# Second attention: the key scores made twice, the second time with tokens on the partitions

## The chip, the cores and the metric

The kernel runs on one core of one Trainium2 chip. The metric is device time in microseconds (us) of one launch; lower is better. The core has a matrix engine (PE; its weight loads are listed apart as PEld), a vector engine (DVE), a scalar engine (ACT), a general engine (POOL) and a queue engine that starts transfers (SP). They run side by side and meet only at semaphores. Results of PE land in PSUM, eight banks of 128 partitions by 512 words of 32 bits; everything else lies in SBUF, 128 partitions wide.

## The reference, cut to what matters

4 x 1024 tokens of 256 numbers go through a linear attention, a mixture of experts, a second attention and the experts again. The change touches the second attention only, which works on landmarks: the 1024 queries and keys of a sequence are averaged in runs of 16 to 64 landmark queries and 64 landmark keys.

```
q, k, v = split(layernorm(x) @ Wqkv + bqkv)          # 16 heads of 16 numbers
q_l, k_l = mean over 16 tokens of q, k               # 64 landmarks per head
attn1 = softmax(q   @ k_l.T)                         # 1024 x 64
attn2 = softmax(q_l @ k_l.T)                         # 64 x 64
attn3 = softmax(q_l @ k.T)                           # 64 x 1024
out   = attn1 @ (pinv(attn2) @ (attn3 @ v))          # pinv: 6 rounds of 3 products
x     = x + out @ Wout + bout                        # then the router of the experts
```

The change concerns `attn3 @ v`, and in passing the scores of `attn2`.

## The kernel before

All of the second attention is one program (`nystrom_attention`, from line 1065). A batch is one of the four sequences: 8 tiles (BT) of 128 tokens. The 256 numbers of a token are two halves (KD) of 128, 8 heads each; two neighbouring heads make a pair, 8 pairs (PR) in all, whose landmarks (2 x 64) fill 128 partitions. Every engine walks the same written order (`batches`), batch by batch:

1. `project` makes q, k (transposed, numbers on the partitions) and v of the batch; for batches after the first it is spread over the inverse of the batch before.
2. `pairs` makes attn2 and attn3 @ v. This is the stage that changes. While it begins, the last three steps of `rows` of the batch before (called tail 0 to 2 in `body`) are still woven in.
3. `inverse` runs the 6 rounds for attn2, on all 8 pairs at once.
4. `rows` makes attn1, the output and the router logits, one token tile per step; `routing` picks the experts of the batch before during the next `pairs`.

Inside `pairs` of the kernel before, one step is one pair, and three pairs are in flight:

- "open": DVE spreads the landmark queries into `q_blk`, zero outside their own head (L1623), so that a 128-row product keeps the heads apart. "landmarks": PE makes the scores of attn2 for all pairs (L1420), DVE subtracts their maximum (L1629, L1631), ACT takes the exponential (L1325).
- PE makes 128 x 1024 scores of a pair in two banks (L1446); DVE takes the maximum along the 1024 keys (L1655) and multiplies it by the scale (L1658); ACT takes the exponential with that maximum as bias and gathers the sum (L1334).
- PE turns the exponentials, eight 128 x 128 transposes into banks 4 and 5 (L1472); ACT evicts one half (L1341), DVE the other (L1663), into `e3T` with tokens on the partitions.
- PE multiplies `e3T` by v, eight products that accumulate over the token tiles (L1459), 32 columns per pair in bank 6.
- "close": PE transposes attn2 (L1428), DVE divides `attn3 @ v` by the sums into `pw` (L1643, L1644), and the inverse starts on PE (L1498).

The order of a step on PE is scores of pair n, values of pair n-2, transposes of pair n-1. All numbers are 32-bit floats. Two of the programs further up use only a part of the matrix engine per product: the linear attention (L342, L352, L362) puts four products side by side by giving each a slice of 32 rows, of 32 columns or of both.

```
for s in range(BT):
    ins = pe.matmul(bank[6][:, 32 * pr:32 * pr + 32], e3T[:, u, s, :], v[:, s, 32 * pr:32 * pr + 32],
                    start=(s == 0), stop=(s == BT - 1))
```

Of the kernel before, what the change touches and what calls it, by code (L numbers as in the profile page):

```python
# [10 lines left out]
ALU = mybir.AluOpType  # L11
# [4 lines left out]
P = 128  # L16
# [6 lines left out]
C_HEAD8 = 256  # L23
C_BLOCK = 264
# [13 lines left out]
def constants(batch_tiles, tiles):  # L38
# [7 lines left out]
    c[:, C_BLOCK:C_BLOCK + 272] = p // 16 == (np.arange(272) // 17 % 8)[None, :]  # L46
# [1018 lines left out]
def nystrom_attention(nc, core, wqkT, wvT, woT, bqk, bv, bo, rwT, rb):  # L1065
# [16 lines left out]
    with ExitStack() as stack:  # L1082
# [18 lines left out]
        v = B.sb("n_v", [P, BT, 256])  # L1101
        q_sum = B.sb("n_q_sum", [P, KD, 64])
        k_sum = B.sb("n_k_sum", [P, KD, 64])
        q_blk = B.sb("n_q_blk", [P, KD, 8, 64])
        k_blk = B.sb("n_k_blk", [P, KD, 8, 64])
        e3 = B.sb("n_e3", [P, 2, BT * P])
        e3T = B.sb("n_e3T", [P, 2, BT, P])
        max3 = B.sb("n_max3", [P, PR])
        neg3 = B.sb("n_neg3", [P, PR])
        sum3 = B.sb("n_sum3", [P, PR])  # L1110
# [25 lines left out]
                 "q_moved q_blk_ready k_blk_ready s2_psum s2_chain s2_shifted e2_ready k_ready kT_psum kT_ready "  # L1136
                 "s3_psum s3_chain neg3_ready e3_ready e3T_psum e3Ta_ready e3Tb_ready b3_psum b3_chain w_ready "
# [33 lines left out]
        def batches(eng, project, pairs, inverse, rows):  # L1171
# [7 lines left out]
            def body(b, more):  # L1179
                pairs(b, "open")  # L1180
                tail(b - 1, 0)
                if eng is nc.tensor:
                    pairs(b, "landmarks")
                    pairs(b, 0)
                    tail(b - 1, 1)
                else:

                    tail(b - 1, 1)
                    pairs(b, 0)
                    pairs(b, "landmarks")  # L1190
# [4 lines left out]
                if more:  # L1195
                    stages(0, project, b + 1)
                pairs(b, PR)
                if more:
                    stages(1, project, b + 1)
# [3 lines left out]
                pairs(b, PR + 1)  # L1203
# [18 lines left out]
        with nc.Block() as block:  # L1222
# [21 lines left out]
            def _(pool):  # L1244

                pool.memset(z_blk[:, :, :], 0.0).then_inc(S["made"], 1)
                pool.wait_ge(S["made"], 1)
# [52 lines left out]
            def _(act):  # L1300
                act.wait_ge(S["loaded"], 16 * 8)
                act.wait_ge(S["made"], 3)

                def project(b, t, stage):
# [6 lines left out]
                    if stage == "qk":  # L1311
                        act.wait_ge(S["qk_psum"], i + 1)
                        if t == 0:

                            at_least(act, S["q_moved"], b)
                            at_least(act, S["s3_psum"], PR * b)
# [5 lines left out]
                def pairs(b, step):  # L1322
# [3 lines left out]
                    elif isinstance(step, int):  # L1326
                        if step == 5 and not first(b):
                            routing.exponentials(act, b - 1)
                        if step < PR:
                            n = PR * b + step  # L1330
                            act.wait_ge(S["neg3_ready"], n + 1)

                            at_least(act, S["e3T_psum"], 2 * (PR * b + max(step - 1, 0)))
                            act.activation(e3[:, step % 2, :].rearrange("p (a s) -> p a s", a=2),  # L1334
                                           psum[:, 2 * (step % 2):2 * (step % 2) + 2, :], ACT.Exp, scale=SIM3,
                                           bias=neg3[:, step:step + 1], accum_out=sum3[:, step:step + 1]).then_inc(S["e3_ready"], 1)
                        if 1 <= step <= PR:
                            n, u = PR * b + step - 1, (step - 1) % 2
                            act.wait_ge(S["e3T_psum"], 2 * n + 1)
                            at_least(act, S["b3_psum"], PR * b + max(step - 2, 0))  # L1340
                            act.activation(e3T[:, u, 0:4, :], bank[4][:, :].rearrange("p (a s) -> p a s", a=4), ACT.Copy).then_inc(S["e3Ta_ready"], 1)  # L1341
# [48 lines left out]
            def _(pe):  # L1390
                pe.wait_ge(S["loaded"], 16 * 8)
                pe.wait_ge(S["made"], 3)
# [23 lines left out]
                def pairs(b, step):  # L1416
                    if step == "landmarks":
                        pe.wait_ge(S["q_blk_ready"], b + 1)
                        for pr in range(PR):
                            ins = pe.matmul(bank[7][:, 64 * pr:64 * pr + 64], q_blk[:, pr // 4, 2 * (pr % 4):2 * (pr % 4) + 2, :],  # L1420
                                            k_sum[:, pr // 4, :], start=True, stop=True)
                        ins.then_inc(S["s2_psum"], 1)
                    if step == "close":
                        pe.wait_ge(S["k_ready"], b + 1)
                        at_least(pe, S["e3Ta_ready"], PR * b + PR)
                        for pr in range(PR):
                            for rows64 in (TOP, LOW):
                                ins = pe.matmul(bank[4][rows64, 64 * pr:64 * pr + 64], pw[rows64, pr, 0:64],  # L1428
                                                ident[rows64, rows64], start=True, stop=True)
                        ins.then_inc(S["kT_psum"], 1)  # L1430
                    if not isinstance(step, int):
                        return
                    if step == 5 and not first(b):

                        pe.wait_ge(S["s2_shifted"], b + 1)
                        routing.count(pe, b - 1, bank[7])
                    if step < PR:
                        n, pr = PR * b + step, step
                        if step == 0:

                            at_least(pe, S["s1_shifted"], 2 * BT * b)
                        else:

# [373 lines left out]
```

## Time and profile before

| | us |
|---|---|
| median of 3 runs (lowest, highest) | 2238.86 (2229.8, 2242.98) |
| the profiled execution | 2226.82 |
| its span, first to last instruction | 2225.0 |
| PE busy in the span | 1927.7 (87%) |
| DVE busy | 1206.1 (54%) |
| ACT busy | 793.7 (36%) |
| PE, scores of attn3 (L1446), 128 records | 65.4 |
| PE, values (L1459), 512 records | 62.8 |
| PE, transposes of exponentials (L1472), 256 records | 38.6 |
| ACT, exponentials of attn3 (L1334), 32 | 35.7 |
| DVE, maxima of attn3 (L1655), 32 | 39.0 |

In the timeline a row is a run of equal instructions: start, length, engine, line, operation, tile of the matrix engine (rows*columns), shape, count, and in brackets how long the engine stood idle before and what ended that. Records of one engine overlap, because their ends are modelled, so the distance between two starts says more than a length. PEclk is the clock granted to PE: 1.00 is 2.4 GHz, half of it 1.2 GHz.

### The profile page before, as it was taken

To read this page: it belongs to the slowest core of one execution; us is meant where nothing else is said; L and a number is where in the kernel's file an instruction comes from. 1 tells how busy PE (TensorE), PEld (TensorE's weight loads), DVE (VectorE), ACT (ScalarE), POOL (GpSimd) and SP (SyncE) were. 2 spreads that over 40 slices of the span, in tenths; PEclk is the share of its full clock that TensorE was granted. 3 is DMA by queue.
4 is the path that set the end of the run, shared out by engine and by line. 5 is a ranking of instruction groups with operands and counts; after the bars stand their busy time and mean duration, and the time that the engine had idled before them with its cause. 6 is when DMAs were issued, how large, how long until landed. Compare 5 with 4: busy or idle time off the path is not lost. (4 is left out here: it accounts for less than half of the span.)

```text
span 2225.0 us, 46798 instructions
## 1 busy us (share of the span) xinstructions
PE 1927.7 (87%) x18632; PEld 1718.6 (77%) x18632; DVE 1206.1 (54%) x3036; ACT 793.7 (36%) x1393; POOL 852.0 (38%) x667
## 2 busy tenths in 40 slices
PE   5888888639999999948988988988981999999998
PEld 4666666439999999936866866866861999999997
DVE  4787777624444444415566566566562544444443
ACT  2222222124445544413232332332231544455443
POOL 1223333446555556511111221221303466555564
PEclk9999999769999999979999999999996999999999
DMA  9400010135344444250000000000101454444442
GB/s 368 197 12 23 33 40 33 52 117 128 100 115 111 124 128 126 62 148 7 2 2 20 21 20 20 21 21 20 41 10 64 127 129 112 104 123 109 128 116 24
DMA packets 108532, 175.61 MB, mean 79 GB/s; under 512 B 13777, under 2 KB 89041, under 8 KB 106321
## 3 DMA queue, kind: packets, MB, share of 16 engines
q1 hardware_dynamic: 79184, 135.32, 18.4%
q0 software_dynamic: 29184, 38.03, 9.0%
q8 instruction: 113, 1.85, 0.4%
q14 instruction: 51, 0.41, 0.1%
HBM read 104.31 MB, written 69.01 MB: 78 GB/s over the span
## 5 line engine op out<-in xcount | busy, mean ns | idle before, releaser
L955 PE MATMUL psum<-g_e_w_high,g_e_hT_high 128*128 128x256 f32 x640 | 182.8, 286 | 7.9 <-DVE g_e_y L1057 4.0
L955 PE MATMUL psum<-f_e_w_high,f_e_hT_high 128*128 128x256 f32 x640 | 182.8, 286 | 7.8 <-DVE f_e_y L1057 3.9
L984 ACT ACTIVATE f_e_h<-psum,expert_b 128x640 f32<-128x640 f32 x128 | 102.0, 797 | 242.2 <-PE psum L942 242.2
L984 ACT ACTIVATE g_e_h<-psum,expert_b 128x640 f32<-128x640 f32 x128 | 102.0, 797 | 241.3 <-PE psum L942 241.3
L956 PE MATMUL psum<-f_e_w_low,f_e_hT_high 128*128 128x256 f32 x640 | 179.3, 280 | 0.0
L956 PE MATMUL psum<-g_e_w_low,g_e_hT_high 128*128 128x256 f32 x640 | 179.3, 280 | 0.0
L957 PE MATMUL psum<-f_e_w_high,f_e_hT_low 128*128 128x256 f32 x640 | 179.2, 280 | 0.0
L957 PE MATMUL psum<-g_e_w_high,g_e_hT_low 128*128 128x256 f32 x640 | 179.2, 280 | 0.0
L940 PE MATMUL psum<-f_e_tokT_high,f_e_w_high 128*128 128x320 f32 x512 | 163.2, 319 | 1.5 <-DVE f_e_tokT_low L1015 1.5
L940 PE MATMUL psum<-g_e_tokT_high,g_e_w_high 128*128 128x320 f32 x512 | 162.8, 318 | 1.5 <-issue 1.5
L942 PE MATMUL psum<-f_e_tokT_high,f_e_w_low 128*128 128x320 f32 x512 | 159.2, 311 | 0.0
L941 PE MATMUL psum<-f_e_tokT_low,f_e_w_high 128*128 128x320 f32 x512 | 159.1, 311 | 0.0
L942 PE MATMUL psum<-g_e_tokT_high,g_e_w_low 128*128 128x320 f32 x512 | 158.8, 310 | 0.0
L941 PE MATMUL psum<-g_e_tokT_low,g_e_w_high 128*128 128x320 f32 x512 | 158.6, 310 | 0.0
L1045 DVE TENSOR_TENSOR f_e_hT_low<-f_e_h,f_e_hT_high 128x640 fp32r<-128x640 f32 x128 | 103.9, 822 | 89.6 <-ACT f_e_hT_high L988 87.4
L1045 DVE TENSOR_TENSOR g_e_hT_low<-g_e_h,g_e_hT_high 128x640 fp32r<-128x640 f32 x128 | 103.9, 822 | 88.6 <-ACT g_e_hT_high L988 86.4
L885 POOL TENSOR_TENSOR f_e_w_low<-expert_w,f_e_w_high 128x2048 fp32r<-128x2048 f32 x16 | 73.5, 4594 | 195.3 <-ACT f_e_w_high L994 195.3
L885 POOL TENSOR_TENSOR g_e_w_low<-expert_w,g_e_w_high 128x2048 fp32r<-128x2048 f32 x16 | 73.5, 4594 | 194.5 <-ACT g_e_w_high L994 194.5
L900 POOL DMA_INDIRECT out<-g_e_y,g_e_row_at x80 | 127.3, 1591 | 37.3 <-issue 21.1
L900 POOL DMA_INDIRECT x_middle<-f_e_y,f_e_row_at x80 | 127.2, 1590 | 37.3 <-issue 21.1
L955 PEld LDWEIGHTS psum<-g_e_w_high,g_e_hT_high 128*128 128x128 f32 x640 | 120.4, 188 | 14.5 <-DVE g_e_y L1057 7.3
L955 PEld LDWEIGHTS psum<-f_e_w_high,f_e_hT_high 128*128 128x128 f32 x640 | 120.4, 188 | 14.4 <-DVE f_e_y L1057 7.2
(274 smaller groups left out, 5249.2 us busy)
## 6 DMA issues: line engine op xcount, KB each, us to landing
expert_w<-in_w SPq DMA_DIRECT2D x64, 1024.0 KB, 9.4
slots_dram<-a_zero SPq DMA_DIRECT2D x2, 10400.0 KB, 46.7
f_e_tok<-slots_dram SPq DMA_DIRECT2D x16, 650.0 KB, 10.8
g_e_tok<-slots_dram SPq DMA_DIRECT2D x16, 650.0 KB, 10.7
x_tokens_a<-in_x SPq DMA_DIRECT2D x4, 1024.0 KB, 10.5
x_middle<-x_tokens_a SPq DMA_DIRECT2D x8, 512.0 KB, 3.1
x_tokens_b<-x_middle SPq DMA_DIRECT2D x4, 1024.0 KB, 9.7
out<-x_tokens_b SPq DMA_DIRECT2D x8, 512.0 KB, 2.9
```

The costliest lines, as they stand in the source:

```text
L885: pool.tensor_tensor(w1_low[:, :, :], w1b[:, :, :], w1_high[:, :, :].bitcast(F32), ALU.subtract).then_inc(w1_split, 1)
L900: pool.indirect_dma_start(out=target[:, :], out_offset=bass.IndirectOffsetOnAxis(ap=row_at[:, v, t:t + 1], axis=0), in_=y[:, v, t, :], in_ ...
L940: pe.matmul(out, high, tokT_high[:, v, k, s], start=(k == 0), stop=False)
L941: pe.matmul(out, high, tokT_low[:, v, k, s], start=False, stop=False)
L942: ins = pe.matmul(out, low, tokT_high[:, v, k, s], start=False, stop=(k == KD - 1))
L955: pe.matmul(out, high, w2_high[:, v, c, :], start=(c == 0), stop=False)
L956: pe.matmul(out, high, w2_low[:, v, c, :], start=False, stop=False)
L957: ins = pe.matmul(out, low, w2_high[:, v, c, :], start=False, stop=(c == KF - 1))
L984: act.activation(h[:, c % RING, :].rearrange("p (a b) -> p a b", a=2), psum[:, 2 * (c % 2):2 * (c % 2) + 2, 0:HALF], ACT.Gelu, bias=b1b[:, ...
L1045: dve.tensor_tensor(hT_low[:, c, :], h[:, c % RING, :], hT_high[:, c, :].bitcast(F32), ALU.subtract).then_inc(h_split, 1)
```

## The change

The scores of attn3 are made twice. The first time (`isinstance(step, int)`) they serve only the maximum: each product uses 32 rows (one pair of heads) of the matrix engine, two pairs side by side, 512 keys per step, and DVE takes the maximum of both pairs at once. `q_par` replaces `q_blk`: a quarter of its size, zero outside the even or odd head. Then ("landmarks") the attn2 scores are made with 32-row products too; the maxima are put in `mx`, turned on PE and copied by ACT to `mT`.

The second time (`("tokens", t)`) the scores come out turned: 128 tokens on the partitions, 8 pairs of 128 landmarks along a row, in banks 0 to 3. Eight further products per tile, of a constant of -1 and 0 (`C_SHIFT`) with `mT`, subtract the maximum while accumulating in the same banks. ACT takes one exponential of 128 x 1024 straight into `e3T`. The values now have v as the weights, with a column of ones that makes the sum, and the exponentials as the moving side; the result (33 rows per pair) is turned back at the end by a copy on ACT and DVE (`b3s`) and four transposes. The transposes of the exponentials, their evictions, `neg3` and the accumulated sums are gone. The landmarks step moves from the start of the stage to its middle; attn2's transposes move from "close" to tile 4; the routing steps of DVE, PE and ACT are spread over the token tiles.

On PE, second batch, start of the stage. Before (n_q_blk: the spread landmark queries, n_e: exponentials of attn3; L1526 to L1564 belong to the tail):

```order
L1420 MATMUL psum<-n_k_sum,n_q_blk 128x64 x8
L1446 MATMUL psum<-n_kT,n_q_blk 128x512 x2
L1526 MATMUL psum<-const,n_o 128x128 x2
L1540 MATMUL psum<-n_wo,n_oT 128x256 x2
L1547 MATMUL psum<-const,n_xr 128x128 x2
L1564 MATMUL psum<-n_rw,n_xrT 128x16 x2
L1446 MATMUL psum<-n_kT,n_q_blk 128x512 x2
L1472 MATMUL psum<-const,n_e 128x128 x8
L1547 MATMUL psum<-const,n_xr 128x128 x2
L1446 MATMUL psum<-n_kT,n_q_blk 128x512 x2
```

After, from the same place (L1450 scores for the maximum, L1428 attn2 scores, L1433 maxima turned, L1474 turned scores, L1481 subtraction):

```order
L1450 MATMUL psum<-n_kT,n_q_par 128x512 x2
L1545 MATMUL psum<-const,n_o 128x128 x2
L1559 MATMUL psum<-n_wo,n_oT 128x256 x2
L1566 MATMUL psum<-const,n_xr 128x128 x2
L1583 MATMUL psum<-n_rw,n_xrT 128x16 x2
L1450 MATMUL psum<-n_kT,n_q_par 128x512 x2
L1566 MATMUL psum<-const,n_xr 128x128 x2
L1450 MATMUL psum<-n_kT,n_q_par 128x512 x2
L1583 MATMUL psum<-n_rw,n_xrT 128x16 x2
L1450 MATMUL psum<-n_kT,n_q_par 128x512 x10
L1428 MATMUL psum<-n_k_sum,n_q_par 128x64 x8
L1433 MATMUL psum<-const,n_mx 128x128
```

The attn2 scores stood first and now stand behind all score products; no transposes stand among the steps.

PE, same batch, end of the stage. Before (L1428 transposes attn2, L1498 begins the inverse):

```order
L1446 MATMUL psum<-n_kT,n_q_blk 128x512 x2
L1459 MATMUL psum<-n_v,n_e3T 128x32 x8
L1472 MATMUL psum<-const,n_e 128x128 x8
L1459 MATMUL psum<-n_v,n_e3T 128x32 x8
L1472 MATMUL psum<-const,n_e 128x128 x8
L1428 MATMUL psum<-const,n_pw 64x64 x16
L1459 MATMUL psum<-n_v,n_e3T 128x32 x8
L1498 MATMUL psum<-n_pw,n_q 64x80 x8
```

After (L1489 values, L1437 the result turned back, L1517 begins the inverse):

```order
L1489 MATMUL psum<-n_e3T,n_v 33x128 x8
L1474 MATMUL psum<-n_q_par,n_kT 128x128 x8
L1481 MATMUL psum<-n_mT,const 128x128 x8
L1489 MATMUL psum<-n_e3T,n_v 33x128 x8
L1474 MATMUL psum<-n_q_par,n_kT 128x128 x8
L1481 MATMUL psum<-n_mT,const 128x128 x8
L1489 MATMUL psum<-n_e3T,n_v 33x128 x16
L1437 MATMUL psum<-const,n_b3s 128x128 x4
L1517 MATMUL psum<-n_pw,n_q 64x80 x8
```

A step of PE was scores, values, transposes; it is turned scores, subtraction, values of the tile before, and the last values are followed by the four transposes.

The core of the diff (declarations, semaphore names and the routing table are left out):

```diff
             @block.tensor
                     if step == "landmarks":
-                        pe.wait_ge(S["q_blk_ready"], b + 1)
-                        for pr in range(PR):
-                            ins = pe.matmul(bank[7][:, 64 * pr:64 * pr + 64], q_blk[:, pr // 4, 2 * (pr % 4):2 * (pr % 4) + 2, :],
-                                            k_sum[:, pr // 4, :], start=True, stop=True)
...
+                        for k in range(KD):
+                            for r in range(4):
+                                rows32 = slice(32 * r, 32 * r + 32)
+                                ins = pe.matmul(bank[4 + r][:, 64 * k:64 * k + 64], q_par[rows32, k, :, :], k_sum[rows32, k, :], start=True, stop=True)
+                                ins.then_inc(S["s2_psum"], 1)
+
+                        pe.wait_ge(S["mx_ready"], b + 1)
+                        pe.wait_ge(S["s2_shifted"], b + 1)
+                        pe.transpose(bank[5][:, 0:P], mx[:, :], ident).then_inc(S["mT_psum"], 1)
                     if step == "close":
...
+                        pe.wait_ge(S["b3_kept"], 2 * b + 2)
+                        for j in range(4):
+                            ins = pe.transpose(bank[5][:, P * j:P * j + P], b3s[:, P * j:P * j + P], ident)
+                        ins.then_inc(S["b3T_psum"], 1)
+                    if isinstance(step, int):
+                        k, r0, c = step // 4, step % 4 // 2 * 2, step % 2
...
+                        elif step >= 2:
+                            pe.wait_ge(S["s3_chain"], PR * b + step - 1)
+                        for r in range(r0, r0 + 2):
+                            rows32 = slice(32 * r, 32 * r + 32)
+                            pe.matmul(bank[2 * (step % 2) + r - r0][:, :], q_par[rows32, k, :, :],
+                                      kT[rows32, k, 512 * c:512 * c + 512], start=True, stop=True).then_inc(S["s3_psum"], 1)
+                    if isinstance(step, tuple):
+                        t = step[1]
...
+                        if t == 0:
+                            pe.wait_ge(S["s3_chain"], PR * b + PR)
                         else:
...
+                            pe.wait_ge(S["e3_ready"], BT * b + t)
+                        if t < BT:
+                            for k in range(KD):
+                                for r in range(4):
+                                    rows32 = slice(32 * r, 32 * r + 32)
+                                    pe.matmul(bank[r][:, P * k:P * k + P], kT[rows32, k, P * t:P * t + P], q_par[rows32, k, :, :],
+                                              start=(k == 0), stop=False, skip_group_check=True)
+                            if t == 0:
+                                pe.wait_ge(S["mT_ready"], b + 1)
+                            for k in range(KD):
+                                for r in range(4):
+                                    rows32 = slice(32 * r, 32 * r + 32)
+                                    ins = pe.matmul(bank[r][:, P * k:P * k + P], cst[rows32, C_SHIFT + P * k:C_SHIFT + P * k + P], mT[rows32, :],
+                                                    start=False, stop=True, skip_group_check=True)
+                                    if k == KD - 1:
+                                        ins.then_inc(S["sT_psum"], 1)
+                        if t >= 1:
+                            u = (t - 1) % 2
+                            for pr in range(PR):
+                                at = 64 * (pr % 2)
+                                ins = pe.matmul(bank[6][at:at + 33, P * (pr // 2):P * (pr // 2) + P], v[:, t - 1, pr, :], e3T[:, u, pr // 4, pr % 4, :],
+                                                start=(t == 1 and pr < 2), stop=(t == BT), skip_group_check=True)
             @block.scalar
+                        act.wait_ge(S["mT_psum"], b + 1)
+                        act.activation(mT[:, :], bank[5][:, 0:P], ACT.Copy).then_inc(S["mT_ready"], 1)
...
+                        act.activation(b3s[0:33, :], bank[6][0:33, :], ACT.Copy).then_inc(S["b3_kept"], 1)
...
+                        act.wait_ge(S["sT_psum"], 4 * (BT * b + t + 1))
+                        at_least(act, S["b3_psum"], 2 * (BT * b + t - 1))
+                        act.activation(e3T[:, t % 2, :, :, :].rearrange("p k r c -> p r k c"),
+                                       psum[:, 0:4, 0:256].rearrange("p r (k c) -> p r k c", k=KD), ACT.Exp, scale=SIM3).then_inc(S["e3_ready"], 1)
             @block.vector
+                        dve.wait_ge(S["s3_psum"], 2 * (PR * b + step + 1))
+                        dve.tensor_reduce(max3[:, c, pr:pr + 2], psum[:, 2 * (step % 2):2 * (step % 2) + 2, :], AX_X, ALU.max).then_inc(S["s3_chain"], 1)
...
+                        dve.tensor_copy(b3s[64:97, :], bank[6][64:97, :]).then_inc(S["b3_kept"], 1)
+                        dve.wait_ge(S["b3T_psum"], b + 1)
+                        b3 = bank[5][:, :].rearrange("p (a c) -> p a c", a=PR)
+                        dve.reciprocal(rec3[:, :], b3[:, :, 32]).then_inc(S["b3_chain"], 1)
```

## Rows read from the trace of the kernel before

**Rows 1.** Windows: stretch, length, busy us of PE, PEld, DVE, ACT, POOL, granted clock, DMA

```profile
150.00:350.00 200.00, 164.85 (x2514) 131.33 (x2502) 153.20 (x442) 50.16 (x161) 68.21 (x105) 0.95 0.09 30
1196.60:1247.60 51.00, 45.69 (x303) 35.29 (x304) 30.14 (x81) 15.43 (x29) 5.73 (x7) 0.93 0.03 11
```

**Rows 2.** Timeline of PE, second batch: start of the stage, a steady step, its end

```profile
1196.66 1.98 PE L1420 MATMUL psum<-n_k_sum,n_q_blk 128*128 128x64 f32 x16
1198.47 1.94 PE L1446 MATMUL psum<-n_kT,n_q_blk 128*128 128x512 f32 x4
...
1202.92 0.62 PE L1564 MATMUL psum<-n_rw,n_xrT 128*128 128x16 f32 x4 [0.47 <-ACT n_xrT L1384]
...
1213.49 1.75 PE L1472 MATMUL psum<-const,n_e 128*128 128x128 f32 x8
1215.04 2.92 PE L1446 MATMUL psum<-n_kT,n_q_blk 128*128 128x512 f32 x4
...
1224.81 0.66 PE L746 MATMUL psum<-n_r_hot_pad,n_r_ones 128*128 128x144 bf16 x8
...
1229.68 1.88 PE L1446 MATMUL psum<-n_kT,n_q_blk 128*128 128x512 f32 x4
1231.40 1.87 PE L1459 MATMUL psum<-n_v,n_e3T 128*128 128x32 f32 x16
1233.11 1.07 PE L1472 MATMUL psum<-const,n_e 128*128 128x128 f32 x8
1234.01 1.88 PE L1446 MATMUL psum<-n_kT,n_q_blk 128*128 128x512 f32 x4
...
1247.55 1.09 PE L1498 MATMUL psum<-n_pw,n_q 64*64 64x80 f32 x16 [0.77 <-DVE n_pw L1644]
...
1251.70 1.15 PE L1491 MATMUL psum<-n_q,n_pw 64*64 64x64 f32 x32
```

**Rows 3.** Timeline of PE, linear attention: products of 32 rows, 32 columns, both

```profile
304.40 1.08 PE L352 MATMUL psum<-a_phi,a_state 32*32 32x128 f32 x32
305.41 0.71 PE L342 MATMUL psum<-a_qm,a_phi 32*128 32x256 f32 x8
306.05 0.42 PE L362 MATMUL psum<-a_sc,a_vz 128*32 128x128 f32 x8
306.29 0.40 PE L362 MATMUL psum<-a_sc,a_ones 128*32 128x128 f32 x8
```

**Rows 4.** Timeline of weight loads, cut to 305.45 to 305.46 us

```profile
305.40 0.20 PEld L342 LDWEIGHTS psum<-a_qm,a_phi 32*128 32x128 f32 x4 [0.20 <-issue]
```

**Rows 5.** Timeline of DVE, second batch

```profile
1204.56 0.17 DVE L1731 TENSOR_TENSOR n_r_logits<-psum,n_bias_r 128x16 f32<-128x16 f32 x1
1204.64 1.22 DVE L1655 TENSOR_REDUCE n_max<-psum 128x1 f32<-128x1024 f32 x1
...
1205.96 0.68 DVE L1629 TENSOR_REDUCE n_max<-psum 128x8 f32<-128x512 f32 x1
1206.68 0.69 DVE L1631 TENSOR_TENSOR n_s<-psum,n_max 128x512 f32<-128x512 f32 x1
...
1247.11 0.29 DVE L1644 TENSOR_TENSOR n_pw<-psum,n_rec 64x128 f32<-64x128 f32 x1
```

**Rows 6.** Timeline of ACT, second batch

```profile
1206.08 1.12 ACT L1334 ACTIVATE n_e<-psum,n_neg 128x1024 f32<-128x1024 f32 x1 [3.21 <-DVE n_neg L1658]
...
1207.40 0.63 ACT L1325 ACTIVATE n_s<-n_s 128x512 f32<-128x512 f32 x1
...
1209.83 0.59 ACT L1341 ACTIVATE n_e3T<-psum 128x512 f32<-128x512 f32 x1
```

**Rows 7.** Timeline of PE, first batch: start and end of the stage

```profile
1034.43 2.06 PE L1420 MATMUL psum<-n_k_sum,n_q_blk 128*128 128x64 f32 x16 [3.34 <-DVE n_q_blk L1623]
1036.29 5.32 PE L1446 MATMUL psum<-n_kT,n_q_blk 128*128 128x512 f32 x8
...
1080.66 1.33 PE L1498 MATMUL psum<-n_pw,n_q 64*64 64x80 f32 x16 [0.78 <-DVE n_pw L1644]
```

More of the change, by code:

```diff
@@ L45, in constants @@
     c[:, C_HEAD8:C_HEAD8 + 8] = p // 16 == np.arange(8)[None, :]
-    c[:, C_BLOCK:C_BLOCK + 272] = p // 16 == (np.arange(272) // 17 % 8)[None, :]
+    for half in range(2):
+        c[:, C_SHIFT + P * half:C_SHIFT + P * half + P] = -1.0 * (p % 32 == half)
     c[:, C_KEEP:C_KEEP + tiles] = (np.arange(tiles) + 1) % batch_tiles != 0
@@ L1194, in body @@
                     pairs(b, step)
[L1195 to L1199, printed above, removed]
+                pairs(b, "landmarks")
+                for t in range(BT):
+                    pairs(b, ("tokens", t))
+                    if more and t >= BT - 2:
+                        stages(t - BT + 2, project, b + 1)
+                pairs(b, ("tokens", BT))
                 pairs(b, "close")
@@ L1325, in pairs @@
                         act.activation(s2[:, :, :], s2[:, :, :], ACT.Exp, scale=SIM2).then_inc(S["e2_ready"], 1)
[L1326 to L1341, printed above, removed]
@@ new lines, in pairs @@
+                        act.wait_ge(S["mT_psum"], b + 1)
+                        at_least(act, S["sT_psum"], 4 * BT * b)
+                        act.activation(mT[:, :], bank[5][:, 0:P], ACT.Copy).then_inc(S["mT_ready"], 1)
+                    if step == ("tokens", 4) and not first(b):
+                        routing.exponentials(act, b - 1)
+                    if step == "close":
+                        act.wait_ge(S["b3_psum"], 2 * (BT * b + BT))
+                        at_least(act, S["b3T_psum"], b)
+                        act.activation(b3s[0:33, :], bank[6][0:33, :], ACT.Copy).then_inc(S["b3_kept"], 1)
@@ L1391, in _ @@
                 pe.wait_ge(S["loaded"], 16 * 8)
[L1392 removed]
+                pe.wait_ge(S["made"], 6)
                 def project(b, t, stage):
@@ L1431, in pairs @@
[L1431 to L1438, printed above, removed]
+                        at_least(pe, S["o_ready"], BT * b)
+                        at_least(pe, S["x_chain"], 4 * BT * b - 3)
+                        at_least(pe, S["logits_read"], BT * b)
@@ L1572, in _ @@
                 dve.wait_ge(S["loaded"], 16 * 8)
-                dve.wait_ge(S["made"], 3)
+                dve.wait_ge(S["made"], 6)
                 routing.prepare(dve)
```

172 lines of the change are left out of this document (74 added, 98 removed).

## The prediction

> **What bounds the kernel now.** I read the windows first, then the timeline of PE over one whole stage, then DVE and ACT at its start, and last the linear attention, because it alone shows 32-row products. In the stage that changes, PE is busy 45.69 of 51.00 us at a granted clock of 0.93, DVE 30.14, ACT 15.43 [rows 1]: PE sets the pace, in a fixed order. A steady step is 4.33 us from scores to scores (1229.68 to 1234.01): scores 1.72, values 1.71, transposes 0.90 by their starts [rows 2]. Eight steps are 34.6 us; the rest of the 50.89 us from 1196.66 to 1247.55 is attn2's scores (1.81), the tail of the batch before, the fill of the pipeline and two stretches at half clock. One of these shows in the rows: transposes of 1.75 for 1.07 us and scores of 2.92 for 1.88, 1.7 us lost, after PE had waited for the first exponential [rows 2].
>
> **Do narrow products lie side by side?** On this the rest stands. Four products of 32 rows by 256 columns take 0.64 us from start to start (305.41 to 306.05) [rows 3]; two full-height products of 512 columns take 1.72 [rows 2], so four of 256 one after another would take the same. Their four weight loads begin together and are over in 0.20 us [rows 4]. Four products of 32 columns by 128 follow each other at 0.24 us, and sixteen of the smallest kind take 1.01 us, 0.25 per four [rows 3]. So a group that fills the array costs what one product costs, 0.24 us for 128 columns. The new kernel's products have 32 rows and all columns, as L342 has, or all rows and half the columns, of which two should fit.
>
> **The change, on the second batch, from 1196.66.** All at full clock first.
>
> (A) Maxima. The attn2 scores no longer stand in front: 1.81 us earlier. A step has two products side by side: 0.71 us as L342 plus 256 more columns, another 0.43 (1.72 for two products of 512 columns is 0.86 for one, 0.43 per 256 columns): 1.14. From above it is 1.94, one behind the other [rows 2]. I take 1.14. The first step is thus 0.80 shorter, and the tail behind it keeps its length, so the first maximum moves from 1204.64 [rows 5] to 1202.0. DVE takes eight of 1.22 us, 1.25 apart with a small gap: 10.0. The score product of step n waits for maximum n-2, and 1.14 plus two hops of 0.15 (L1644 ends at 1247.40, L1498 begins at 1247.55 [rows 2, 5]) just fits under it. DVE must, however, take the last router logits between the second and third maximum, and on PE these (0.62 [rows 2]) stand behind the third step's scores: 0.9 us of waiting. Last maximum over: 1202.0 + 10.0 + 0.9 = 1212.9.
>
> (B) Bridge to the first exponential. DVE: join the maxima 0.17 (as L1731), attn2's maximum 0.68, subtraction 0.69 [rows 5]. PE waits for it with everything behind it, then turns the maxima while ACT takes attn2's exponential (0.63); ACT then copies the turned maxima (no row; between the 0.59 of a 512-column copy and nothing; I take 0.35) [rows 6]. PE subtracts, two groups of four: 0.6. With four hops of 0.15: 3.6. First token exponential at 1216.5. None of this overlaps any of the stage's work, where before attn2 was hidden under the first pairs.
>
> (C) Token tiles. The banks of the turned scores are single, so a tile is a closed chain: exponential 1.11 (L1334 has the size [rows 6]), sixteen products in four groups, 4 x 0.24 + 0.20 for the tail = 1.16 (a record of L362 is 0.42 long and the next run starts 0.24 later [rows 3]), and two hops that I put at 0.18 together: 2.45 us. The values run under the exponential: eight products in four pairs, again 1.16 with their tail, against 1.29 of cover, so some 0.15 to spare. Should the pairs not overlap, the values cost 8 x 0.24 and the tile 0.8 more. Tile 3 also has the router's counts (0.66) and tile 4 attn2's transposes (32 records of the same shape as L1491: 1.15) [rows 2]; less the spare 0.15 each: 1.5. Seven cycles, an exponential and these: 17.2 + 1.1 + 1.5 = 19.8; the last exponential ends at 1236.3. DVE has only routing steps here, in gaps of 2.45; ACT's evictions are gone.
>
> (D) Close. Hop, last values 1.16, copies on DVE (0.69, as L1631; ACT's 0.59 beside it), hop, four transposes (half of 1.07), hop, reciprocal about 0.2, two products of 0.29 partly overlapped, hop [rows 2, 5, 6]: 3.7. Before, the way from the last values to the inverse was only hop and divisions. The inverse begins at 1240.0, not 1247.55: 7.5 us saved.
>
> (E) Clock. In B and under the first exponential PE is idle for nearly all of 4 to 5 us. Before, the idle time in front of a stage of the first batch (3.34 us) was followed by four scores of 5.32 us, where 1.88 is usual for two [rows 7]: 1.6 lost; in the second batch 1.7. I charge 1.7 once per batch; two such dips are the upper end, none the lower. Net 5.8 us per batch, for the three batches that have a tail in front: 17.4.
>
> First batch: 46.2 us before [rows 7]. The spread of the queries is a quarter as wide; I take 1.1 us off the wait, estimated from the 3.34. The first three steps of scores run at half clock (2.1 apart); then maxima to 1047.3, bridge 3.6, tiles 19.3 (no counts), close 3.7: 1073.9 plus a dip of 1.7 makes 1075.6, against 1080.66: 5.0. No transfer is issued in any moved step, so SP and POOL's queue are as before; the three added fills on POOL run once, ahead of the first batch, and are put at nothing (at most about 1 us).
>
> Sum: 22.4 us. The profiled execution would go from 2226.82 to 2204.4. The median of the runs is 12 us above that execution; taken from the median, 2238.86 - 22.4 = 2216 us, which I forecast.
>
> **A rule against the change.** Each tile switches twice between products of 32 rows and of half the columns. The trace has such a switch at 305.41: the weight loads stood idle 0.20 us before it, but the matmuls of the old shape were still draining (L352 would end at 305.48) when the new began [rows 3, 4]. So a switch costs at most 0.2 us of loads not made ahead, and I charged nothing for those that lie in the exponential's shadow.
> The Trainium skill, "TensorEngine Tiling (Array Packing)", section Key Properties, says that a change of tiling mode drains the engine, which would forbid that overlap; the trace does not agree as far as starts go.
>
> **Rivals.**
> (1) Every switch is on the path: 0.2 us before scores and 0.2 before values. PE then needs 2.72 per tile and the chain 2.65; 0.27 x 8 = 2.2 per batch, with the spare gone another 0.3. Saved 3.3 a batch, 13 in all: 2226. For it: the spare is only 0.15. Against: starts overlap in the trace.
> (2) Slower: the clock does not come back in the token tiles, because each has PE waiting for an exponential. At half clock scores and values cost 2.1 each with tails: 4.3 us per tile instead of 2.45, 14.8 more per batch, against 7.5 saved: 7.3 lost, 29 in all, 2268. It decides from 3.4 us per tile. Against: the stage with narrow products runs at 0.95 though PE is busy only 164.85 of 200 us there [rows 1], and at half clock PE would have no gap at all.
> (3) The narrow products do not overlap here, so the change does not do what it says: sixteen at 0.24 are 3.9, values 1.9, 5.8 per tile plus hops: 27 more per batch in C and 5 in A, some 97 in all: 2336. Rows 3 and 4 speak against it.
> (4) The saving is paid back in B and D: two or three dips instead of one, copies longer than taken. Two more dips (3.4 a batch) leave 2.4 a batch, 2229.
> (5) No dips, and half-clock stretches of the old stage gone too: 8 to 9 a batch, 2205.
>
> **Chances.** The forecast 0.55, (1) 0.12, (4) 0.13, (5) 0.12, (2) 0.06, (3) 0.02. About 0.5% (11 us) is what a measurement of this kernel can tell from no change. Under 2227.7 lie the forecast, (5), and most of (1): 0.77. Within: (4) and the rest of (1): 0.15. Above: (2), (3): 0.08. The forecast's own range, from one dip more to none, is 2209 to 2223; with (1), (4), (5) and a few us either way in the median, 2195 to 2238.
>
> **What would show it.** In the new profile: the max step's two products end within 1.2 us (over 1.7: rival 3); maxima 1.25 apart on DVE; 3.6 us from the last maximum to the first token exponential; exponentials of token tiles 2.45 apart, with PE's idle time there ended by ACT (over 2.7 and no idle time: rival 1; over 3.4: rival 2); one slow stretch of PE after the bridge; 3.7 us from the last exponential to the inverse; the stage near 45 us in batch two. I am wrong if the tile chain is longer than 3.4 us or the bridge and close together exceed 15.

## The result and the profile after

The changed kernel takes 2218.76 us (median of 5 runs, 2214.71 to 2220.94) against 2238.86 (2229.8 to 2242.98): a ratio of 0.9913 [0.9885, 0.9941]. A second set of runs gave 2218.44 against 2234.22, 0.9930 [0.9906, 0.9953]. Some 16 to 20 us are saved. The two executions that were profiled show less: 2218.76 against 2226.82, 8.1 us. Both observations need an explanation, since the prediction's sum was made against the latter.

The windows of the changed kernel, columns as in [rows 1]: the linear attention, the second batch's stage from its first scores to the inverse, and in it the later max steps, the bridge with the first token tiles, and the other tiles.

```profile
150.00:350.00 200.00, 165.90 (x2502) 132.77 (x2498) 152.88 (x439) 49.80 (x160) 68.18 (x105) 0.94 0.09 29
1192.40:1239.90 47.50, 39.49 (x500) 26.44 (x500) 25.72 (x73) 10.90 (x15) 5.72 (x7) 0.78 0.04 12
1199.20:1211.80 12.60, 12.01 (x44) 5.35 (x44) 8.54 (x8) 0.00 (x0) 3.07 (x3) 0.53 0.00 0
1211.80:1220.70 8.90, 6.01 (x81) 5.01 (x81) 6.39 (x19) 2.92 (x4) 0.00 (x0) 0.52 0.01 2
1220.70:1236.30 15.60, 14.71 (x334) 12.28 (x331) 5.51 (x28) 6.24 (x7) 0.55 (x1) 1.00 0.01 2
```

The stage is 47.4 us long where it was 50.9 [rows 1], and its mean granted clock fell from 0.93 to 0.78. The last column but two is the one to read: 0.53 and 0.52 in the first half, 1.00 in the second. The surprise is the third line: PE is busy 12.01 of 12.60 us there, and the clock stays near its lower level (1.2 GHz).

PE's timeline of the same stage, which answers to [rows 2]:

```profile
1192.47 1.13 PE L1450 MATMUL psum<-n_kT,n_q_par 32*128 32x512 f32 x4
...
1198.20 0.41 PE L1566 MATMUL psum<-const,n_xr 128*128 128x128 f32 x2 [0.27 <-DVE n_r_logits L1751]
1199.24 1.43 PE L1450 MATMUL psum<-n_kT,n_q_par 32*128 32x512 f32 x4 [0.63 <-DVE n_max L1649]
1200.60 1.03 PE L1583 MATMUL psum<-n_rw,n_xrT 128*128 128x16 f32 x4
1201.57 8.08 PE L1450 MATMUL psum<-n_kT,n_q_par 32*128 32x512 f32 x18
...
1213.47 0.45 PE L1433 MATMUL psum<-const,n_mx 128*128 128x128 f32 x1 [2.22 <-DVE n_s L1659]
...
1217.16 1.24 PE L1474 MATMUL psum<-n_q_par,n_kT 32*128 32x128 f32 x16 [1.22 <-ACT n_e3T L1343]
...
1229.11 0.73 PE L1474 MATMUL psum<-n_q_par,n_kT 32*128 32x128 f32 x16 [0.22 <-ACT n_e3T L1343]
1229.66 0.62 PE L1481 MATMUL psum<-n_mT,const 32*128 32x128 f32 x16
1230.21 1.07 PE L1489 MATMUL psum<-n_e3T,n_v 128*33 128x128 f32 x16
1231.51 0.73 PE L1474 MATMUL psum<-n_q_par,n_kT 32*128 32x128 f32 x16 [0.22 <-ACT n_e3T L1343]
...
1239.86 0.77 PE L1517 MATMUL psum<-n_pw,n_q 64*64 64x80 f32 x16 [1.02 <-DVE n_pw L1673]
```

The same four records of L1450 (two products, two records each) last 1.13 at the start, and 1.80 in the run of 18 (8.08 x 4 / 18, the tail of the last record in it). The router's product of 128 rows beside it takes 1.03 for 0.62 of [rows 2]. At 1229.11 a steady tile begins: 2.40 us from L1474 to L1474, with 0.22 idle, ended by ACT.

DVE and ACT in the same stage, answering to [rows 5, 6] (the last number in brackets is the idle time before, and what ended it):

```profile
1197.98 2.34 DVE L1649 TENSOR_REDUCE n_max<-psum 128x2 f32<-128x1024 f32 x2
...
1208.61 1.23 DVE L1649 TENSOR_REDUCE n_max<-psum 128x2 f32<-128x1024 f32 x1 [0.24 <-PE psum L1450]
1210.58 1.22 DVE L1649 TENSOR_REDUCE n_max<-psum 128x2 f32<-128x1024 f32 x1 [0.74 <-PE psum L1450]
1211.83 0.17 DVE L1653 TENSOR_TENSOR n_mx<-n_max 128x8 f32<-128x8 f32 x1
1211.92 0.68 DVE L1657 TENSOR_REDUCE n_max<-psum 128x8 f32<-128x512 f32 x1
1212.63 0.69 DVE L1659 TENSOR_TENSOR n_s<-psum,n_max 128x512 f32<-128x512 f32 x1
```

```profile
1213.95 0.28 ACT L1331 ACTIVATE n_mT<-psum 128x128 f32<-128x128 f32 x1
1216.09 1.02 ACT L1343 ACTIVATE n_e3T<-psum 128x1024 f32<-128x1024 f32 x1 [1.85 <-PE psum L1481]
1219.40 1.02 ACT L1343 ACTIVATE n_e3T<-psum 128x1024 f32<-128x1024 f32 x1 [2.29 <-PE psum L1481]
...
1230.43 1.02 ACT L1343 ACTIVATE n_e3T<-psum 128x1024 f32<-128x1024 f32 x1 [1.37 <-PE psum L1481]
1232.82 1.02 ACT L1343 ACTIVATE n_e3T<-psum 128x1024 f32<-128x1024 f32 x1 [1.37 <-PE psum L1481]
1235.22 1.02 ACT L1343 ACTIVATE n_e3T<-psum 128x1024 f32<-128x1024 f32 x1 [1.37 <-PE psum L1481]
```

The first two maxima follow each other at once; later DVE waits 0.24 or 0.74 for PE before each, so PE sets the pace of the maxima, not DVE. The first two exponentials of tokens are 3.31 apart, the last three 2.39.

The first batch (answering to [rows 7]): behind a wait of 2.54 us its first two max steps run at full clock (eight records in 1.99 us), the next five at half clock (twenty in 8.93).

```profile
1034.08 1.99 PE L1450 MATMUL psum<-n_kT,n_q_par 32*128 32x512 f32 x8 [2.54 <-DVE n_q_par L1643]
1036.56 8.93 PE L1450 MATMUL psum<-n_kT,n_q_par 32*128 32x512 f32 x20 [0.49 <-DVE n_max L1649]
...
1077.37 0.77 PE L1517 MATMUL psum<-n_pw,n_q 64*64 64x80 f32 x16 [1.02 <-DVE n_pw L1673]
```

### The profile page after: what moved, and what is told of

It reads as the page before. It is cut to its first block and busy times, and to the rows that moved or that the text cites. A ratio compares the mean times of both kernels' runs of the same rounds, so it can differ in the third digit from the quotient of the medians.

```text
span 2216.9 us, 48126 instructions
## 1 busy us (share of the span) xinstructions
PE 1911.1 (86%) x19420; PEld 1689.4 (76%) x19420; DVE 1182.2 (53%) x2980; ACT 774.3 (35%) x1337; POOL 851.0 (38%) x670
```

## The experiments

The table has the kernels that were timed in several runs; those with a single run are given in the text. The last column is the sum of the four stages, first scores to inverse, in each one's profiled execution.

| kernel | median us | ratio to before | four stages, us |
|---|---|---|---|
| before | 2238.86 | | 199.0 |
| after | 2218.76 | 0.9913 [0.9885, 0.9941] | 190.3 |
| after, again | 2218.44 | 0.9930 [0.9906, 0.9953] | 190.4 |
| four slices | 2201.79 | 0.9864 [0.9835, 0.9892] | 172.9 |
| four slices, again | 2200.04 | 0.9831 [0.9801, 0.9862] | |
| one full-height product per step | 2236.55 | 1.0011 [0.9991, 1.0032] | 214.9 |
| four slices, filled | 2189.65 | 0.9794 [0.9762, 0.9825] | |
| four slices, filled, again | 2186.41 | 0.9785 [0.9755, 0.9815] | 164.8 |
| four slices, more filled | 2189.78 | 0.9805 [0.9776, 0.9835] | 160.2 |

**Is the gain there?** The changed kernel, unedited.

> The changed kernel once more, as the base of this series on its own chip. If the gain of 20 us in the medians is the change's own, the ratio is again near 0.991. If the profiled pair is nearer the truth (2226.8 against 2218.8, 9.5 us from the start of the second attention to its last router product), the ratio is 0.995 to 0.996 and the rest was the spread of the kernel before.

Its median differs by 0.3 us from the first set's; the profiled execution took 2221.32 us. The gain is there, and its stages (190.4 us) agree with the first trace's.

**Where is the rest of it?** The kernel before, unedited, profiled twice more.

> The kernel before once more, for its trace. Of the median's gain of 16 to 20 us the first pair of traces shows 8.1; the profiled execution of before was 2226.82 us, at the low end of a spread of 2220 to 2245. Theory 1: the spread of before lies in the second attention itself, in stretches at half clock that come in some executions and not in others: an execution near 2235 has a stage of the second batch longer than 50.89 us, and the inverse of the last batch then begins after 1586 (1581.60 in the first trace). Theory 2: the spread lies outside (experts, first attention, loads): the four stages are 46.2 and 50.9 us within 0.3, and the time from the last router product (1680.9) to the end is longer or the second attention starts later than 1034.4.

> The same kernel as the run beside it, a second execution under a profile: whether the place where the time differs is the same one. Theory 1: the stages differ between the two executions by as much as the times do. Theory 2: the stages agree within 0.3 us each and the difference lies before 1034 or behind 1681.

The two took 2226.87 and 2236.49 us. The first repeats, in sum, the trace that the prediction was made from (stages 44.9, 51.0, 52.6, 50.9: 199.3 us for 199.0). The second has stages of 44.8, 55.2, 50.8 and 55.2, and its last router product begins at 1688.82 instead of 1680.58. Of the 9.7 us by which it is longer than the first trace, 1.4 lie ahead of the first stage, 7.1 in the four stages and the rest behind them. PE at the start and at the end of its second batch's stage, and a window of the start:

```profile
1196.23 2.56 PE L1420 MATMUL psum<-n_k_sum,n_q_blk 128*128 128x64 f32 x16
1198.58 3.07 PE L1446 MATMUL psum<-n_kT,n_q_blk 128*128 128x512 f32 x4
...
1247.06 3.62 PE L1459 MATMUL psum<-n_v,n_e3T 128*128 128x32 f32 x16
1251.45 1.33 PE L1498 MATMUL psum<-n_pw,n_q 64*64 64x80 f32 x16 [0.78 <-DVE n_pw L1644]
```

```profile
1196.20:1201.00 4.80, 4.80 (x21) 3.49 (x21) 0.87 (x4) 0.00 (x0) 0.40 (x1) 0.64 0.00 0
```

These are the rows 1.98, 1.94, 1.87 and 1.09 of [rows 2], stretched by half clock at both ends of the stage. Theory 1 holds: of nine stages of the later batches in three traces six last 50.8 to 51.0 us, one 52.6 and two 55.2. The traced execution near the median has two of the long kind; the one that I argued from has none. In the window the clock falls though PE is busy for all 4.80 us, with products of 128 rows; ahead of it, from 1191.8 to 1196.2, PE was busy 4.36 of 4.40 us. What makes the clock fall there no run shows. Against the third trace the changed kernel saves 206.1 - 190.3 = 15.8 us in its stages, which is what the medians show.

**Why do the maxima run at half clock?** In the changed kernel, the score products of the max steps alone made from all 128 rows, with the landmark queries spread as before:

```diff
-                            pe.matmul(bank[2 * (step % 2) + r - r0][:, :], q_par[rows32, k, :, :],
-                                      kT[rows32, k, 512 * c:512 * c + 512], start=True, stop=True).then_inc(S["s3_psum"], 1)
+                            pe.matmul(bank[2 * (step % 2) + r - r0][:, :], q_blk[:, k, 2 * r:2 * r + 2, :],
+                                      kT[:, k, 512 * c:512 * c + 512], start=True, stop=True).then_inc(S["s3_psum"], 1)
```

> The maxima's scores from products of the full 128 rows (with the old spread queries), everything else as changed. Same count of products, same 512 columns. Theory 1, the half clock of the maximum steps goes with the two-slice products: granted clock of that stretch above 0.85, a step stays at 1.72 us (full height at full clock costs what two slices cost at half), bridge 3.7 us instead of 4.3 and the first three token exponentials 2.4 to 2.8 apart instead of 3.3 and 2.7; about 2 us per batch less, 1 to 1.7 us more for spreading the queries. Theory 2, the clock falls because PE waits in the tail ahead and comes back when it likes: clock stays 0.5 to 0.6, steps of 3.4 us, 13 us per batch more.

One run, 2225.97 us. PE in its first and in its second batch, and then windows: the first batch's max steps in two parts, the second batch's max steps, and its bridge with the first tiles:

```profile
1041.20 16.63 PE L1450 MATMUL psum<-n_kT,n_q_blk 128*128 128x512 f32 x32 [6.29 <-DVE n_q_blk L1646]
...
1212.23 8.83 PE L1450 MATMUL psum<-n_kT,n_q_blk 128*128 128x512 f32 x20
```

```profile
1041.20:1046.50 5.30, 5.30 (x7) 2.21 (x8) 1.23 (x1) 0.00 (x0) 0.00 (x0) 0.50 0.00 0
1046.50:1057.80 11.30, 11.30 (x31) 4.78 (x29) 7.35 (x6) 0.00 (x0) 0.00 (x0) 1.00 0.00 0
1212.20:1221.00 8.80, 8.80 (x23) 3.72 (x23) 6.21 (x6) 0.00 (x0) 0.88 (x1) 1.00 0.00 0
1221.00:1231.20 10.20, 6.65 (x98) 5.49 (x97) 7.63 (x20) 2.91 (x4) 0.00 (x0) 0.67 0.01 2
```

In the second batch's max steps the clock is 1.00 where the changed kernel had 0.53, with PE busy without a gap here, and there from 1199.24 on. That comparison is not clean, since the clock had been at 1.00 from 1200.1 on, through a tail in which the products of 128 rows kept PE busy 10.82 of 12.10 us (5.01 of 6.80 in the changed kernel's tail, 1192.4 to 1199.2). A step of two products one behind the other at full clock takes 1.72 us, and two side by side at half clock take the same: so the narrow products won nothing in the steps where they were meant to. The first batch is the clean one: behind a wait of 6.29 us the run of 32 begins at 0.50 and goes on at 1.00, as it didn't in the 8.93 us of the changed kernel's run, and PE has no gap in either. So whether the clock comes back in this stretch hangs on the kind of product, full or narrow, and not on PE being busy. The rest of theory 1 did not come: the clock falls again in the bridge, which takes 4.27 us (4.29 in the changed kernel), the exponentials of the first three tiles are 3.31 and 2.65 apart, and the four stages add to 191.5 us, not less than the 190.3 of the changed kernel.

**How much do maxima and subtraction cost?** The kernel without them; the removed lines, with cuts:

```diff
-                            pe.matmul(bank[2 * (step % 2) + r - r0][:, :], q_par[rows32, k, :, :],
-                                      kT[rows32, k, 512 * c:512 * c + 512], start=True, stop=True).then_inc(S["s3_psum"], 1)
...
-                        dve.tensor_reduce(max3[:, c, pr:pr + 2], psum[:, 2 * (step % 2):2 * (step % 2) + 2, :], AX_X, ALU.max).then_inc(S["s3_chain"], 1)
...
-                                    ins = pe.matmul(bank[r][:, P * k:P * k + P], cst[rows32, C_SHIFT + P * k:C_SHIFT + P * k + P], mT[rows32, :],
-                                                    start=False, stop=True, skip_group_check=True)
```

> Leaves out the first making of the scores, the maxima, their turning and the subtraction (the softmax is made without it); it prices what these cost. Theory 1: with no two-slice products the token tiles begin at full clock or get there within one tile; exponentials 1.9 to 2.0 apart (2.39 less the subtraction's 0.55, bounded by 1.02 + 0.73 + 0.2); the stage of the second batch near 28 us instead of 47.4, some 75 to 80 us in all. Theory 2: the same length, but half clock in the first two or three tiles, 2 to 3 us per batch more than that.

One run, 2155.45 us: 63 less than after, not 75 to 80. The steady exponentials of tokens on ACT:

```profile
1201.67 1.02 ACT L1339 ACTIVATE n_e3T<-psum 128x1024 f32<-128x1024 f32 x1 [1.61 <-PE psum L1458]
1203.61 1.02 ACT L1339 ACTIVATE n_e3T<-psum 128x1024 f32<-128x1024 f32 x1 [0.93 <-PE psum L1458]
```

They are 1.94 apart instead of 2.39: the subtraction is 0.45 of each tile, some 14 us in 32 tiles. That leaves 49 for the max steps and the bridge, 12 per batch: there was more to win there than in the subtraction. On the clock theory 2 holds: it is 0.50 from 1184.0 to 1196.6 in the second batch, through the end of the tail and the first two tiles, though the kernel has no two-slice products. PE waits a good deal there (busy 8.76 of 12.60 us). So the two-slice products are not needed for a half-clock stretch; with them it lasts while PE is busy, too.

**Fewer, wider max steps.** Four steps of four 32-row slices by 512 keys instead of eight of two slices; attn2's scores, maximum and exponential moved between them:

```diff
+        BIG = {0: 0, 3: 1, 4: 2, 5: 3}
...
+                            for r in range(4):
+                                rows32 = slice(32 * r, 32 * r + 32)
+                                pe.matmul(bank[4 * (g == 2) + r][:, :], q_par[rows32, g // 2, :, :],
+                                          kT[rows32, g // 2, 512 * (g % 2):512 * (g % 2) + 512], start=True, stop=True).then_inc(S["s3_psum"], 1)
...
+                            dve.tensor_reduce(max3[:, g % 2, 4 * (g // 2):4 * (g // 2) + 4], psum[:, 4 * (g == 2):4 * (g == 2) + 4, :], AX_X, ALU.max).then_inc(S["s3_chain"], 1)
```

> Maxima from four slices side by side, 512 keys, four steps of 128 x 2048 instead of eight of 128 x 1024; attn2's scores, maximum and subtraction moved in between, where DVE would wait for the next scores. Theory 1: the clock of the maximum stretch is well over 0.53; DVE sets the pace with 2.35 us per step; from the first score product to the last maximum 17 us instead of 19.3, bridge 2.2 to 2.7 instead of 4.3, first tiles at full clock: 5 to 7 us per batch, 20 to 28 us in all against the changed kernel. Theory 2: clock as low as now (PE is busy only some 45% of the stretch): the maxima still fit under DVE, bridge 2.7 to 3.2, tiles as now: 3 us per batch, 12 in all.

> Four slices without filling, as the base of this pair on the same chip: ratio to the kernel before near 0.986 as in the last series; the version with filling is 0.003 to 0.004 below it if filling works.

2201.79 and 2200.04 us: some 17 to 18 less than after, between the two theories' 12 and 20. Its second batch, PE and DVE:

```profile
1198.69 3.93 PE L1453 MATMUL psum<-n_kT,n_q_par 32*128 32x512 f32 x16
...
1208.01 0.47 PE L1423 MATMUL psum<-const,n_mx 128*128 128x128 f32 x1 [2.70 <-DVE n_mx L1663]
```

```profile
1200.88 6.87 DVE L1651 TENSOR_REDUCE n_max<-psum 128x4 f32<-128x2048 f32 x3 [0.40 <-PE psum L1453]
```

At half clock still (1.97 per step of four slices), as theory 2 has it, but now DVE is the pace: three maxima of 2.29 without a gap. The bridge shrinks from 4.29 to 2.9 us, since attn2 is out of it. The stage is 44.6 us.

**Does one full-height product per step bring the clock back?** To each max step of the changed kernel:

```diff
+                        for _ in range(1):
+                            pe.matmul(bank[7][:, 256:320], ident, cst[:, 0:64], start=True, stop=True)
```

> The changed kernel with one product of full height (128 rows, 64 columns, into a bank that nobody reads) behind the scores of each maximum step; its result is not used. Theory 1, the half clock of the maximum steps stays because PE does nothing but two-slice products there: the clock comes back within the stretch, the later steps fall from 1.72 to 1.3 to 1.4 us, the whole stretch is 1 to 3 us shorter, granted clock above 0.75. Theory 2, the clock fell on PE's waits in the tail and the kind of product does not matter: PE was busy without a break already, the clock stays near 0.53, and each step gets half a us longer (2.2 us), 3 to 4 us per batch, some 14 us in all.

2236.55 us, 18 more than after: theory 2's outcome. PE in the second batch, and the window of its max steps:

```profile
1214.15 2.08 PE L1450 MATMUL psum<-n_kT,n_q_par 32*128 32x512 f32 x4
1216.15 0.69 PE L1453 MATMUL psum<-const 128*128 128x64 f32 x2
1216.77 2.08 PE L1450 MATMUL psum<-n_kT,n_q_par 32*128 32x512 f32 x4
```

```profile
1205.40:1221.40 16.00, 16.00 (x39) 6.38 (x38) 6.62 (x7) 0.38 (x1) 1.88 (x2) 0.50 0.00 0
```

PE is busy all of 16 us, the clock is 0.50, and the added product makes each step 0.9 longer (2.63 for 1.72). Theory 2's reason, that the kind of product does not matter, does not go with the first batch of the full-height run; one product of 64 columns per step did not bring the clock back, and wider ones in that place were not run.

**Full-height products where PE waits.** To the four-slice kernel, products of 128 rows by 256 columns: two behind the first max step, four behind the last scores, two behind the first tile's subtraction:

```diff
+                        pe.wait_ge(S["s3_chain"], 4 * b + 3)
+                        for _ in range(4):
+                            pe.matmul(bank[7][:, 256:512], ident, cst[:, 0:256], start=True, stop=True)
```

> The version with four slices, and idle stretches of PE filled with products of full height whose result is not used: two of 256 columns in the wait of the tail, four behind the last scores for the maximum, two behind the first token tile's subtraction. If the half clock of bridge and first tiles comes from PE standing idle there: exponentials of the first three tiles 2.4 to 2.7 apart (3.31 and 2.62 without), bridge 2.2 instead of 2.9, about 2 us per batch, 8 in all less than without filling. If it does not: the fillers run at half clock, stand in the way of the turning of the maxima and of the second tile, and it is 1 to 2 us per batch slower than without.

> The base of this pair: ratio to the kernel before near 0.979 again.

2189.65 and 2186.41 us, the lowest of all: ratio 0.979 to before, and 10.4 us less than the four-slice kernel timed beside it (2200.04). Its second batch (the repeat):

```profile
1197.45 3.93 PE L1459 MATMUL psum<-n_kT,n_q_par 32*128 32x512 f32 x16
...
1204.17 2.81 PE L1424 MATMUL psum<-const 128*128 128x256 f32 x8
1206.82 0.28 PE L1426 MATMUL psum<-const,n_mx 128*128 128x128 f32 x1
1207.02 0.73 PE L1481 MATMUL psum<-n_q_par,n_kT 32*128 32x128 f32 x16
```

The maxima are at half clock as before; the filling begins at half clock, and behind it everything runs at full clock: L1481 0.73 for the 1.24 that L1474 took in the changed kernel. The first three exponentials are 2.40 apart at once, the bridge is 1.8 us, the stage 42.4.

**More of them.** One more such product ahead of attn2's scores and one ahead of the third max step:

```diff
+                            for _ in range(1):
+                                pe.matmul(bank[7][:, 256:512], ident, cst[:, 0:256], start=True, stop=True)
```

> The version with four slices and filling, with two more products of full height whose result is not used: one of 256 columns behind the last router product (PE waits 0.6 us there) and one ahead of the third scores for the maximum. If the half clock of the maximum stretch (two score groups in 3.93 us where 2.1 would do) also comes from PE's waits ahead of it: attn2's scores 0.7 instead of 1.13, score groups of 1.1, the second to fourth maxima begin 1.0 to 1.5 us earlier, 4 to 6 us in all. If the stretch stays at half clock: the filler ahead of the third scores delays them by 0.9 and the third maximum waits 0 to 0.5 us, up to 2 us in all slower.

2189.78 us, no better than the run of the filled kernel beside it (2186.41), where 4 to 6 us less were expected. The max steps now run at full clock, as the window of the second batch's last three shows (a step of four slices takes 1.13 there), but PE is idle in it for 1.15 us: DVE's maxima set the pace.

```profile
1193.50:1198.70 5.20, 4.05 (x35) 1.24 (x30) 4.82 (x4) 0.63 (x1) 1.35 (x1) 1.00 0.00 0
```

What is won in the second batch's stage (41.2 for 42.4 us) goes into the inverse, which begins at half clock:

```profile
1226.25 0.98 PE L1531 MATMUL psum<-n_pw,n_q 64*64 64x80 f32 x16 [1.02 <-DVE n_pw L1689]
1226.97 1.12 PE L1537 MATMUL psum<-n_q,n_pw 64*64 64x64 f32 x16
1227.82 1.33 PE L1531 MATMUL psum<-n_pw,n_q 64*64 64x80 f32 x16
```

At full clock the like products take 0.66 and 0.75. All four stages win 4.6 us; the inverses behind the second and third lose 2.7, and 4.1 are lost behind the last stage. Why the clock falls just there in this kernel, and not in the other, no run shows.

## Why the prediction was right, and where it was not

2216 us was forecast, 2218.76 came. The tiles and the close came as predicted; the maxima did not, and the nearness of the sum is in part luck. The steps for the second batch:

| step | predicted us | after |
|---|---|---|
| A, stage start to the last maximum's end | 16.2 | 19.3 |
| B, to the first token exponential | 3.6 | 4.3 |
| C, to the end of the last exponential | 19.8 | 20.1 |
| D, to the inverse | 3.7 | 3.6 |
| E, one dip of the clock | 1.7 | inside A to C |
| stage | 45.0 | 47.4 |

**The mechanism was right in the tiles and the close.** Narrow products lie side by side: two of 512 columns end within 1.13 us (predicted 1.14), a tile's chain is 2.39 us (2.45) with PE's idle time ended by ACT, as forecast, and the values of half the columns pair up (1.07 for sixteen records). Rival 3 is out. So is rival 1: a tile changes shape twice, and the only idle time is that 0.22. Rival 2 is out beyond the second tile: PE waits for ACT in the steady tiles, and the clock is 1.00. The four weight loads over in 0.20 us that I read in [rows 4] were what a cut of 0.01 us showed of eight loads in 0.31 us; the starts of the products bear the argument without them. The close is right to 0.1 us.

**The mis-sized term is the clock, in A, which E did not cover.** I took the maxima "all at full clock" and charged one dip of 1.7 us in the bridge. The clock fell within the third max step, some 0.7 us after its start at 1199.24 (0.53 over the 12.6 us from 1199.2 is 0.76 us at full clock and the rest at half), behind waits of 0.27 and 0.63 us. It did not come back for the rest of the maxima, the bridge and the first tiles: some 20 us at half clock, where one dip loses 1.7. Steps take 1.72 where I had DVE's 1.25. The second batch lost 3.1 us in A, 0.7 in B and 0.4 in C and won 0.1 in D, less the 1.7 charged: 2.4. In the third batch the clock fell earlier, ahead of 1357.57, and the first token exponential came 26.0 us after the start (19.8 predicted); the fourth's after 24.2. Stages of 47.4, 50.6 and 49.0 us save 3.5, 0.3 and 2.0, not 5.8 each; the first batch saves 2.9, not 5.0: I had its first three max steps at half clock and the rest at full, and it was the first two at full and the rest at half. In all 8.7 us, against the 22.4 of the sum.

The view that I argued from did not bear this out: the linear attention has its narrow products at 0.95 [rows 1], but mixed with products of other shapes; the max steps have none but two slices of 32 rows for 8 us at a time. The first batch of the full-height run shows that the clock comes back under those products, and the changed kernel that it doesn't under two narrow slices. That PE's waits in the tail bring it down is argued only: filling the waits kept the clock at 1.00 through the stages of three of four batches of the last kernel, but in the third trace of before it fell with PE busy. The Trainium skill, "TensorE: Matmul & The Clock Gate", Part 1, holds that sustained work releases the clock; the trace does not agree for these products, with 0.53 at 12.01 of 12.60 us busy.

**Why the time was close all the same.** My start was wrong the other way. I set the median's 12 us above the profiled execution down as an offset that both kernels share. The third trace of before shows most of it to be half-clock stretches in the old stage, 4.3 us in each of two batches (7.1 us over all four stages), and the changed kernel has not got that stage any more; its profiled execution is its own median. Sum too large by 14 against the profiled pair, start too high by about as much: the forecast's nearness owes much to that, and to that extent it is luck. In size the profiled pair is rival 4's case (9.8 us saved), but its dips were to lie in B and D, and B was only 0.7 longer and D as taken; the half clock cost most in A. Rival 5's 2205 needed no dips; there were more, not fewer.

**B** was undersized by 0.7. Its terms as listed add to 3.7, not 3.6, and PE's transposes, subtraction and scores in it ran at half clock (L1474 1.24 for 0.73, L1481 1.08 for 0.62). That it overlaps nothing was predicted, and it was the part most undersized after A: attn2 moved out of it is worth 1.4 us of the bridge in the four-slice kernel.

## What to carry to other kernels

Count a narrow product's gain at the clock which its own stretch will have: products of 32 rows that fill half the array, in a row by themselves, won nothing over full-height ones, because the one kind ran at 1.2 GHz and the other at 2.4. Where PE must wait anyway ahead of a chain that depends on its clock, a few full-height products in the wait can pay (here some 10 us in 2200), and one beside each narrow step only cost time here (18 us). And ahead of a sum against one trace, ask whether that execution is a typical one: three traces of the kernel before show stages of 50.9 and of 55.2 us.

## What was not expected of the hardware

- PE busy without a gap for 16.0 us at a granted clock of 0.50 (two slices of 32 rows by 512 columns, and a product of 128 rows by 64 columns behind each pair). Products of 128 rows by 512 columns, without a gap too, brought it from 0.50 to 1.00.
- Four slices of 32 rows ran at either clock: 1.97 us a step in the filled kernel, 1.13 in the more filled one, where two more products of 128 rows by 256 columns stood in PE's waits. What in these decides was not separated.
- Products of 33 columns run two side by side: eight of 128 rows by 33 columns, 128 columns moving, in 1.07 us, where one after another at the 0.24 of [rows 3] they would take 1.92.
- PE busy for all of 4.80 us with products of 128 rows, and the clock fell in it (0.64, third trace of before).
